# Attention over 16 heads: the 32-row layout of query and key parts by transfers between places of SBUF instead of TensorE products and ScalarE copies

## The chip, the cores and the metric

One NeuronCore of a Trainium2 chip runs the whole program. Its engines work side by side and meet by semaphores: TensorE (PE, products into the eight banks of PSUM), VectorE (DVE), ScalarE (ACT), GpSimd (POOL), and SyncE (SP), which here only hands out DMA transfers. The metric is the device time of one execution in microseconds: 1390.07 as the median of three runs (1386.63 to 1391.84).

## The reference

Four layers follow one another on two sequences of 1024 tokens of width 128. The change touches only the attention of the last layer; the layers ahead of it are a gated recurrence, a mixture of 16 experts, and a recurrence with GELU of 1024 steps, and behind it come 8 experts. The attention, cut to what matters:

```python
Q = (hs @ q_w + q_b).reshape(B, S, H, HD).transpose(0, 2, 1, 3)      # H = 16, HD = 8
K = (hs @ k_w + k_b).reshape(B, S, H, KPH).transpose(0, 2, 1, 3)     # KPH = 4
V = (hs @ v_w + v_b).reshape(B, S, H, KPH).transpose(0, 2, 1, 3)
scores = jnp.einsum('bhsk,bhtk->bhst', Q[..., :KPH], K) / math.sqrt(KPH)
attn = jax.nn.softmax(scores, axis=-1)
ao = jnp.einsum('bhst,bhtv->bhsv', attn, V)
```

A head's query and key have only four numbers each, but every head has a full 1024 x 1024 matrix of scores.

## The kernel before

**Parts and terms.** q and k are computed in float32 for all heads (`d_qk`, 64 rows of q and 64 of k by 2048 tokens) and split into `PARTS` = 3 bfloat16 parts whose sum is the float32 number (`d_part`): a cast, a subtraction, a cast, a subtraction, a cast for each chunk of 512 tokens. VectorE splits batch 0 (L1481 to 1488), GpSimd batch 1 (L1284 to 1292). A product of two float32 numbers is made of six products of parts (`TERMS`), so a head needs 6 x 4 = 24 rows of the contraction, and three more rows (from `MAX_ROW` = 24) take off the row maximum: the key side holds -1 there, the query side the three parts of the maximum.

**The 32-row layout.** `d_rows` holds for each of `GROUPS` = 8 groups (a batch and four heads) and each side (0 query, 1 key) 4 heads x 32 rows by 1024 tokens. Each head's row k of term t is a copy of one row of one part. `spread(i)` makes one half (512 tokens) of one side of one group: on TensorE three products with 0/1 selection matrices `d_sel` (L1361 to 1372), on ScalarE a copy from PSUM into `d_rows`, for the key side with a bias column that puts in the -1 (L1233 to 1240). There are 32 such layouts. The first four (group 0) come ahead of the loop; `spread_at(t)` puts the others at t = 0 to 20, one at each, and at t = 21, 23, ... 33.

**The loop.** The order of work is written out by hand. A group has two halves of the queries, a half has `UNITS` = 16 units, so there are 256 units. At step t TensorE makes the `scores` of unit t (two products of 32 rows with 512 keys), VectorE takes their `maximum`, and `LAG` = 21 units later TensorE makes the scores again with the maximum taken off (`weights`), ScalarE takes their exponential, and three units on `values` sums them up. `q_and_max` builds the query rows with the maximum once per half. While a unit has no `values`, TensorE gets an `idle_product` (`lull`), whose result is not used. Scores share two pairs of PSUM banks (`take_pair`); layouts, query rows and weights share three (`take_slot`).

**The queue of SP.** In the attention SP only loads the first weights of the experts that follow (L1204 to 1209). The constants of the attention are loaded in the GELU recurrence after its first segment (L748 to 755), `d_sel` (768 KB) among them.

Of the kernel before, what the change touches and what calls it, by code (L numbers as in the profile page):

```python
# [8 lines left out]
BF16 = mybir.dt.bfloat16  # L9
# [103 lines left out]
def build(nc, a, out):  # L113
    ctx = ExitStack()
    with ctx:
        def sb(name, shape, dt=F32):
            return ctx.enter_context(nc.sbuf_tensor(name, shape, dt))

        def sem(name):
            return ctx.enter_context(nc.semaphore(name))  # L120

        banks = ctx.enter_context(nc.psum_tensor("banks", [P, 8, 512], F32))
        ps = [banks[:, i, :] for i in range(8)]
        m = {
            "x": sb("x", [P, NT, D]), "xn": sb("xn", [P, NT, D]), "xT": sb("xT", [P, B * T]),
            "stats": sb("stats", [P, NT, 6]), "small": sb("small", [P, 4, NT]),
            "ident": sb("ident", [P, P]), "banks": banks,
        }
        m["att"] = {
            "wqk": sb("d_wqk", [P, P]), "wv": sb("d_wv", [P, LAT]), "wo": sb("d_wo", [LAT, D]), "col": sb("d_col", [P, 3]),  # L130
            "vb": sb("d_vb", [P, LAT]), "sel": sb("d_sel", [P, NHG, 2, PARTS, P], BF16), "idb": sb("d_idb", [P, P], BF16),
            "ld_c": sem("d_ldc"),
        }
        g = {"ld_x": [sem(f"ld_x{i}") for i in range(NC)], "ld_id": sem("ld_id")}
        with ExitStack() as own:
            gated_recurrence(nc, own, a, m, g, ps)
        with ExitStack() as both:
            m["wt"] = both.enter_context(nc.sbuf_tensor("wt", [P, WR, 3, D], F32))
            m["comb"] = both.enter_context(nc.sbuf_tensor("comb", [P, NT, E0], F32))
            with ExitStack() as own:  # L140
                grouped_experts(nc, own, a, m, ps)
            with ExitStack() as own:
                gelu_recurrence(nc, own, a, m, ps)
        with ExitStack() as own:
            attention_experts(nc, own, a, m, ps, out)
# [492 lines left out]
def gelu_recurrence(nc, own, a, m, ps):  # L638
# [93 lines left out]
    with nc.Block() as block:  # L732
        @block.sync
        def _(sp):
            for k, name in enumerate(("AT", "BT", "CT")):
                sp.dma_start(wABC[:, k, :], a[name]).then_inc(ld_a, 16)
            for k, name in enumerate(("gamma", "beta")):
                sp.dma_start(gb[:, k, :], a[name].rearrange("(o e) -> o e", o=1).broadcast_to([P, D])).then_inc(ld_a, 16)
            w = a["moe0"][0:E0].rearrange("(f k) r c -> k f r c", k=WR)
            for c in range(SEGS - 1):  # L740
                for f in range(E0 // WR):
                    for j in range(WR):


                        sp.wait_ge(down_ps, c * (4 * E0) + f * (4 * WR) + 4 * (j + 1))
                        sp.dma_start(wt[:, j].rearrange("p m c -> p (m c)"),
                                     w[j, f:f + 1].rearrange("o r c -> r (o c)")).then_inc(ld_w[j], 16)
                if c == 0:  # L748
                    att = m["att"]
                    for dst, name in (("wqk", "wqk"), ("wv", "wv1"), ("wo", "wo1"), ("idb", "identb")):  # L750
                        sp.dma_start(att[dst][:], a[name]).then_inc(att["ld_c"], 16)
                    for k, name in enumerate(("bqk", "ob1", "rows")):
                        sp.dma_start(att["col"][:, k:k + 1], a[name].rearrange("(p o) -> p o", o=1)).then_inc(att["ld_c"], 16)
                    sp.dma_start(att["vb"][:], a["vb1"].rearrange("(o e) -> o e", o=1).broadcast_to([P, LAT])).then_inc(att["ld_c"], 16)
                    sp.dma_start(att["sel"][:].rearrange("p g s k c -> p (g s k c)"), a["sel"]).then_inc(att["ld_c"], 16)

        @block.scalar
        def _(act):
# [298 lines left out]
NE = 16  # L1057
EXP_BANKS = 3
NM = 2 * PARTS - 1
ATT_LOADS = 16 * 9  # L1060
T_END = ALL_UNITS + LAG + PV_LAG


def selections():

    import numpy as np
    sel = np.zeros((2, H3, KPH, NHG, 2, PARTS, HG, 32), np.float32)
    for h in range(H3):
        for t, parts in enumerate(TERMS):
            for side in range(2):  # L1070
                for k in range(KPH):
                    sel[side, h, k, h // HG, side, parts[side], h % HG, t * KPH + k] = 1
    return sel.reshape(P, NHG * 2 * PARTS * P)


SPREADS = [(n, side, h) for n in range(GROUPS) for side in (1, 0) for h in range(2)]


def half_of(unit):
# [5 lines left out]
def values_at(unit):  # L1085

    g, u = (unit - PV_LAG) // UNITS, (unit - PV_LAG) % UNITS
    if not 0 <= g < HALVES:
        return []
    return [(UNITS // 2 * g + u // 2, u % 2)]  # L1090


def lull(t):

    return LAG <= t < ALL_UNITS and not values_at(t - LAG)


def turn_at(t):
# [23 lines left out]

def slot_uses():

    spreads, rows, exps, n = {}, {}, {}, 0
    for i in range(4):
        spreads[i] = n
        n += 1
    for t in range(ALL_UNITS + LAG):
        i = spread_at(t)  # L1130
        if i:
            spreads[i] = n
            n += 1
        unit = t - LAG
        if rows_at(unit) is not None:
            rows[rows_at(unit)] = n
            n += 1
        if unit >= 0:
            for j in range(2):
                exps[2 * unit + j] = n  # L1140
                n += 1
    return spreads, rows, exps


def spread_at(t):

    i = 4 + t if t < LAG else 4 + LAG + (t - LAG) // 2 if (t - LAG) % 2 == 0 else 0
    return i if i < len(SPREADS) else 0


def attention(nc, own, a, m, ps, e):
# [11 lines left out]
    sb, sem = scoped(nc, own)  # L1163
    x, xn, xT, stats, small, ident = (m[k] for k in ("x", "xn", "xT", "stats", "small", "ident"))
    banks, mla = m["banks"], e["mla"]
    wqk, wv, wo, col, vb, sel, idb = (m["att"][k] for k in ("wqk", "wv", "wo", "col", "vb", "sel", "idb"))
    ld_c = m["att"]["ld_c"]
    NORMED = seg_tiles(SEGS - 1)
    CHUNKS = (0, 2, 1, 3)
# [2 lines left out]
    part = sb("d_part", [P, PARTS, B * T], BF16)  # L1172
    vall = sb("d_vall", [P, GROUPS, TB, HG, KPH])
    vs = sb("d_vs", [P, 2, TB, HG, 32])
    rows = sb("d_rows", [P, 2, GROUPS, T], BF16)
    qm = sb("d_qm", [P, 2, CH], BF16)
    mx = sb("d_mx", [P, 2, 2, 4, HG])
    mtop = sb("d_mtop", [P, 2, 4, HG])
# [10 lines left out]
    pair_ps, pair_out, slot_ps, slot_out = (sem("d_" + n) for n in ("pair_ps", "pair_out", "slot_ps", "slot_out"))  # L1189
    pv, ot_done, aoT_ps, aoT_done, mla_ps, fin = (sem("d_" + n) for n in ("pv", "ot", "aoT_ps", "aoT", "mla_ps", "fin"))  # L1190
    turn_ps = sem("d_turn_ps")
    SPREAD, QROWS, EXPS = slot_uses()
    PAIR, TURN = pair_uses()

    def slot(n):
# [5 lines left out]
    with nc.Block() as block:  # L1201
        @block.sync
        def _(sp):
            w = a["moe1"].rearrange("(f k) r c -> k f r c", k=2)  # L1204
            for k in range(2):
                sp.dma_start(e["wt"][:, k].rearrange("p m c -> p (m c)"), w[k, 0]).then_inc(e["ld_w"][k], 16)
# [5 lines left out]
        def _(act):  # L1212
# [17 lines left out]
                q_and_k(q)  # L1230
            nc.scalar.preload_act_table(ACT.Exp)

            def spread(i):  # L1233
                n, side, h = SPREADS[i]
                act.wait_ge(slot_ps, SPREAD[i] + 1)
                dst = rows[:, side, n, CH * h:CH * h + CH]
                if side:
                    nc.scalar.activation(dst, slot(SPREAD[i])[:], ACT.Identity, bias=col[:, 2:3]).then_inc(slot_out, 1)
                else:
                    nc.scalar.copy(dst, slot(SPREAD[i])[:]).then_inc(slot_out, 1)  # L1240

            def q_rows(g):
                act.wait_ge(slot_ps, QROWS[g] + 1)
                nc.scalar.copy(qm[:, g % 2, :], slot(QROWS[g])[:]).then_inc(slot_out, 1)
# [10 lines left out]
                    act.wait_ge(turn_ps, g - 1)  # L1255
                nc.scalar.copy(ot[:, g % 2, :], ps[7][:]).then_inc(ot_done, 1)  # L1256

            for i in range(4):
                spread(i)
            for t in range(ALL_UNITS + LAG):  # L1260
                if spread_at(t):
                    spread(spread_at(t))
                unit = t - LAG
                if rows_at(unit) is not None:
                    q_rows(rows_at(unit))
# [61 lines left out]
        def _(pe):  # L1327
# [30 lines left out]
                if n >= 2:  # L1358
                    pe.wait_ge(pair_out, n - 1)

            def spread(i):  # L1361
                n, side, h = SPREADS[i]
                c = (n // NHG) * T + CH * h
                take_slot(SPREAD[i])
                if SPREADS[i - 1][0] == NHG - 1 and n == NHG:
                    pe.wait_ge(split_b, PARTS * NC // B)
                for k in range(PARTS):
                    if i < 4:
                        pe.wait_ge(split, PARTS * (c // CH) + k + 1)
                    mm = nc.tensor.matmul(slot(SPREAD[i])[:], sel[:, n % NHG, side, k, :], part[:, k, c:c + CH],  # L1370
                                          start=(k == 0), stop=(k == PARTS - 1))
                mm.then_inc(slot_ps, 1)

            def idle_product(bank):

                nc.tensor.matmul(bank[:], idb[:], rows[:, 1, 0, 0:CH], start=True, stop=True)

            def scores(unit):
                g, n, qh, u = half_of(unit)
# [2 lines left out]
                take_pair(use)  # L1382
                if lull(unit):
                    idle_product(ps[pair(use)])
                if u == 0 and qh == 0:
                    pe.wait_ge(slot_out, SPREAD[4 * n + 3] + 1)
                at = CH * qh + P * tile
                for j in range(2):
                    r = 32 * (2 * heads + j)
# [50 lines left out]
                    mm = nc.tensor.transpose(ps[pair(TURN[g])][:, P * i:P * i + P], ot[:, g % 2, P * i:P * i + P], ident[:])  # L1440
                mm.then_inc(turn_ps, 1)

            for i in range(4):
                spread(i)
            pe.wait_ge(v_done, B)
            for t in range(T_END):
                unit = t - LAG
# [1 line left out]
                    turn_outputs(turn_at(t))  # L1449
                elif t < ALL_UNITS:  # L1450
                    scores(t)
                if spread_at(t):
                    spread(spread_at(t))
                if rows_at(unit) is not None:
                    q_and_max(rows_at(unit))
                if 0 <= unit < ALL_UNITS:
# [303 lines left out]
```

## Time and profile before

| | |
|---|---|
| median of three runs | 1390.07 us (1386.63 to 1391.84) |
| the profiled execution's own time | 1389.21 us |
| its span | 1387.4 us |
| instructions | 32694 |
| TensorE busy | 1318.5 us (95%) |
| VectorE busy | 870.5 us (63%) |
| ScalarE busy | 772.9 us (56%) |
| GpSimd busy | 78.0 us (6%) |
| SP's DMA queue (q1) | 18144 packets, 18.56 MB |

The profile is of one execution. Busy times are sums over the span, which has stages with different limits; the attention runs from 884.8 us to about 1256 us. Times in the sections below are counted from the start of the span. "PEclk" is the clock that was granted to TensorE, 1.00 for 2.4 GHz and 0.50 for 1.2 GHz.

### The profile page before, as it was taken

The page shows a single profiled execution, that of the slowest core. Times are in us where ns is not written, and L with a number is a line of the kernel's source. Part 1 is how long each engine was busy: PE and PEld are TensorE (multiplying, and loading weights), DVE is VectorE, ACT ScalarE, POOL GpSimd, SP SyncE. Part 2 cuts the span into 40 slices and gives each one's busy share as a digit, 9 for nine tenths or more (in the row PEclk, how much of TensorE's full clock was granted, in tenths as well). Part 3 has the DMA queues.
Part 4 walks back from the last instruction along what each step waited for, and adds up shares of the span by engine and source line. Part 5 has one row for each costly group of instructions (what it writes and reads, how often), then busy time and mean ns, then how long its engine had stood idle before and what let it go on. Part 6 is the DMA issues. An engine that isn't in the chain of part 4 may idle for free. (4 is left out here: it accounts for less than half of the span.)

```text
span 1387.4 us, 32694 instructions
## 1 busy us (share of the span) xinstructions
PE 1318.5 (95%) x12246; PEld 847.2 (61%) x12246; DVE 870.5 (63%) x2801; ACT 772.9 (56%) x3893; POOL 78.0 (6%) x130
## 2 busy tenths in 40 slices
PE   5798799999999999999999999799999999999998
PEld 3565467888788887888866666423333333336776
DVE  5894974555555554555544442788999999933333
ACT  3101123555555555555555555368989898994333
POOL 0360000000000000000000000310000000000000
PEclk9899999999999999999999999899999999998999
DMA  2001021001000000000000000000000000000001
GB/s 54 0 1 35 13 60 40 20 25 53 19 19 24 20 25 13 25 25 24 3 2 2 2 2 2 16 1 1 2 1 2 1 1 2 1 2 8 15 20 34
DMA packets 19128, 21.35 MB, mean 15 GB/s; under 512 B 3800, under 2 KB 17696, under 8 KB 18976
## 3 DMA queue, kind: packets, MB, share of 16 engines
q1 hardware_dynamic: 18144, 18.56, 4.7%
q8 instruction: 93, 1.52, 0.5%
q10 hardware_dynamic: 832, 0.79, 0.2%
q14 instruction: 59, 0.48, 0.1%
HBM read 18.29 MB, written 1.05 MB: 14 GB/s over the span
## 5 line engine op out<-in xcount | busy, mean ns | idle before, releaser
L794 PE MATMUL banks<-c_fill,c_A 128*128 128x320 f16 (+1 forms) x1760 | 422.4, 282 | 0.0
L1003 DVE TENSOR_TENSOR c_h<-c_hall,c_h 128x2 f16<-128x2 f32 x1024 | 164.1, 160 | 328.1 <-ACT c_hall L769 328.1
L767 ACT ACTIVATE c_h<-banks 128x2 f16<-128x2 f32 x1024 | 176.4, 172 | 278.8 <-PE banks L842 274.4
L1504 DVE TENSOR_REDUCE d_mx<-banks 128x2 f32<-128x1024 f32 x256 | 295.9, 1215 | 9.7 <-PE banks L1390 7.5
L1250 ACT ACTIVATE d_ex<-banks 128x512 f32<-128x512 f32 x512 | 269.2, 604 | 20.9 <-PE banks L1417 17.3
L845 PE MATMUL banks<-c_h,c_A 128*128 128x2 f16 x1024 | 181.7, 177 | 0.0
L809 PE MATMUL banks<-xT,wt 128*128 128x128 f32 x768 | 179.1, 315 | 0.0
L837 PE MATMUL banks<-c_h,c_A 128*128 128x2 f16 x1024 | 178.5, 174 | 0.0
L769 ACT ACTIVATE c_hall<-banks 128x2 f32<-128x2 f32 x1024 | 177.2, 173 | 0.0
L1430 PE MATMUL banks<-d_ex,d_vs 128*32 128x256 f32 x2048 | 163.2, 391 | 10.2 <-ACT d_ot L1256 10.1
L771 ACT ACTIVATE c_hq<-banks 128x2 f16<-128x2 f32 x1023 | 171.2, 167 | 0.0
L842 PE MATMUL banks<-c_hq,c_A 128*128 128x2 f16 x1023 | 170.9, 167 | 0.0
L838 PE MATMUL banks<-c_h,c_A 128*128 128x2 f16 x1024 | 167.1, 163 | 0.0
L794 PEld LDWEIGHTS banks<-c_fill,c_A 128*128 128x128 f16 x1760 | 158.7, 102 | 0.0
L837 PEld LDWEIGHTS banks<-c_h,c_A 128*128 128x128 f16 x1024 | 97.9, 96 | 68.5 <-ACT c_h L767 51.6
L845 PEld LDWEIGHTS banks<-c_h,c_A 128*128 128x128 f16 x1024 | 97.9, 96 | 38.8
L809 PEld LDWEIGHTS banks<-xT,wt 128*128 128x128 f32 x768 | 119.3, 195 | 0.0
L1417 PE MATMUL banks<-d_qm,d_rows 32*128 32x512 bf16 x512 | 116.9, 381 | 0.2 <-ACT d_ex L1250 0.2
L842 PEld LDWEIGHTS banks<-c_hq,c_A 128*128 128x128 f16 x1023 | 97.6, 95 | 28.5
L1390 PE MATMUL banks<-d_rows 32*128 32x512 bf16 x512 | 99.1, 384 | 3.0 <-ACT d_rows L1240 0.8
L838 PEld LDWEIGHTS banks<-c_h,c_A 128*128 128x128 f16 x1024 | 100.6, 98 | 0.0
L1430 PEld LDWEIGHTS banks<-d_ex,d_vs 128*32 128x32 f32 x2048 | 40.9, 108 | 81.7 <-issue 60.8
(251 smaller groups left out, 1715.9 us busy)
## 6 DMA issues: line engine op xcount, KB each, us to landing
wt<-in_moe SPq DMA_DIRECT2D x64, 192.0 KB, 2.4
e_wt<-in_moe SPq DMA_DIRECT2D x8, 256.0 KB, 2.7
x<-in_x SPq DMA_DIRECT2D x4, 256.0 KB, 4.3
out_dram<-x SPq DMA_DIRECT2D x4, 256.0 KB, 2.3
d_sel<-in_sel SPq DMA_DIRECT2D x1, 768.0 KB, 5.8
wo_rep<-in_WoT ACTq DMA_DIRECT2D x8, 64.0 KB, 5.0
b_wsh<-in_moe SPq DMA_DIRECT2D x2, 192.0 KB, 3.1
ident<-in_ident ACTq DMA_DIRECT2D x1, 64.0 KB, 2.5
```

The costliest lines, as they stand in the source:

```text
L767: nc.scalar.activation(h1[:, s, :], guess(s), ACT.Gelu, scale=1.0 / ZSCALE).then_inc(h1_done, 1)
L769: nc.scalar.activation(hall[:, :, t], full(s), ACT.Gelu, scale=1.0 / ZSCALE).then_inc(hf_done, 1)
L771: nc.scalar.activation(hq[:, s, :], full(s), ACT.Gelu, scale=1.0 / ZSCALE).then_inc(hq_done, 1)
L794: nc.tensor.matmul(ps[6 - 2 * (s // HALF)][:, P:P + n], A12[:, 0, :], fill[:, 0:n], start=False, stop=True, skip_group_check=True)
L809: nc.tensor.matmul(ps[2 * bool(up) + i // 2][:, P * (i % 2):P * (i % 2) + P], wt[:, u % WR, int(bool(up)), :], xT[:, t:t + P], start=True, ...
L837: nc.tensor.matmul(z, A12[:, 1, :], h1[:, prev, :], start=False, stop=True, skip_group_check=True)
L838: nc.tensor.matmul(z, A12[:, 0, :], h1[:, prev, :], start=False, stop=True, skip_group_check=True)
L842: nc.tensor.matmul(guess(s), A12[:, 0, :], (hq if t else h1)[:, prev, :], start=False, stop=True, skip_group_check=True).then_inc(guess_ps, 1)
L845: nc.tensor.matmul(z, A12[:, 0, :], h2[:, prev, :], start=False, stop=True, skip_group_check=True).then_inc(z_ps, 1)
L1250: nc.scalar.activation(ex[:, op % NE, :], slot(EXPS[op])[:], ACT.Exp, scale=0.5).then_inc(slot_out, 1)
L1430: mm = nc.tensor.matmul(ps[7][32 * hh:32 * hh + 32, c:c + 256], vs[:, n % 2, tt, hh, :], ex[:, (HG * k + hh) % NE, c:c + 256], start=(tt = ...
L1504: nc.vector.tensor_reduce(mx[:, g % 2, kh, tile, 2 * heads:2 * heads + 2], banks[:, pair(use):pair(use) + 2, :], AX, ALU.max).then_inc(pai ...
```

## The change

The layout is made by DMA. For each group, side, term and head, SP issues one transfer of four partitions from `d_part` to `d_rows`: 48 for a group with 1024 tokens each (2 KB a partition), and for group 0 two times 48 with 512 tokens. In group 0 they follow the splits part by part; from group 2 on SP waits until group n - 2 has landed, and at group 4 for the splits of batch 1. The scores of a group wait for all of its transfers. Two semaphores count them by turns. `d_sel`, the selection matrices, `spread` and its places in the order are gone; `d_rows` is now allocated ahead of all layers, and its rows 24 to 31 of each head (0 on the query side, -1 on the key side) are loaded once in the GELU recurrence by four transfers of 256 KB. `lull` is now true in the first 21 units too, where two idle products stand in each unit, and the idle product reads `d_part`. The loads of the experts' first weights come behind the 432 transfers.

```diff
-            "vb": sb("d_vb", [P, LAT]), "sel": sb("d_sel", [P, NHG, 2, PARTS, P], BF16), "idb": sb("d_idb", [P, P], BF16),
+            "vb": sb("d_vb", [P, LAT]), "rows": sb("d_rows", [P, 2, GROUPS, T], BF16), "idb": sb("d_idb", [P, P], BF16),
...
-                    for k, name in enumerate(("bqk", "ob1", "rows")):
+                    for k, name in enumerate(("bqk", "ob1")):
...
-                    sp.dma_start(att["sel"][:].rearrange("p g s k c -> p (g s k c)"), a["sel"]).then_inc(att["ld_c"], 16)
+                    for h in range(HG):
+                        sp.dma_start(att["rows"][32 * h + MAX_ROW:32 * h + 32].rearrange("p s n t -> p (s n t)"),
+                                     a["rows"]).then_inc(att["ld_c"], 16)
...
-ATT_LOADS = 16 * 9
+ATT_LOADS = 16 * 11
...
 def lull(t):
 
-    return LAG <= t < ALL_UNITS and not values_at(t - LAG)
+    return t < ALL_UNITS and not values_at(t - LAG)
...
-    SPREAD, QROWS, EXPS = slot_uses()
+    QROWS, EXPS = slot_uses()
+    rows_in = [sem(f"d_rows_in{k}") for k in range(2)]
+    ROWS_IN = 16 * 2 * HG * len(TERMS)
...
         @block.sync
         def _(sp):
+            def copy_rows(n, h, side, term, wide):
+                k = TERMS[term][side]
+                at = T * (n // NHG) + CH * h
+                for g in range(HG):
+                    to, src = 32 * g + KPH * term, LAT * side + KPH * (HG * (n % NHG) + g)
+                    sp.dma_start(rows[to:to + KPH, side, n, CH * h:CH * h + wide],
+                                 part[src:src + KPH, k, at:at + wide]).then_inc(rows_in[n % 2], 16)
+
+            for n in range(GROUPS):
+                if n >= 2:
+                    sp.wait_ge(rows_in[n % 2], ROWS_IN * (n // 2 + (n % 2 == 0)))
+                for h in range(2 if n == 0 else 1):
+                    for k in range(PARTS):
+                        if n == 0:
+                            sp.wait_ge(split, PARTS * h + k + 1)
+                        if n == NHG and h == 0 and k == 0:
+                            sp.wait_ge(split_b, PARTS * NC // B)
+                        for side in (1, 0):
+                            for term in range(len(TERMS)):
+                                if TERMS[term][side] == k:
+                                    copy_rows(n, h, side, term, CH if n == 0 else T)
...
-            for i in range(4):
-                spread(i)
             for t in range(ALL_UNITS + LAG):
-                if spread_at(t):
-                    spread(spread_at(t))
...
                 if lull(unit):
                     idle_product(ps[pair(use)])
+                    if unit < LAG:
+                        idle_product(ps[pair(use)])
                 if u == 0 and qh == 0:
-                    pe.wait_ge(slot_out, SPREAD[4 * n + 3] + 1)
+                    pe.wait_ge(rows_in[n % 2], ROWS_IN * (n // 2 + 1 + (n % 2 == 0)))
...
-            for i in range(4):
-                spread(i)
+            pe.wait_ge(split, 1)
             pe.wait_ge(v_done, B)
             for t in range(T_END):
...
-                if spread_at(t):
-                    spread(spread_at(t))
...
+        "rows": np.repeat([0, -1], GROUPS * T)[None].repeat(32 - MAX_ROW, 0).astype(mb.dt.np(mb.dt.bfloat16)),
```

## Rows read from the trace of the kernel before

**Rows 1.** The page's slices: VectorE's busy tenths in 40 equal slices of the span.
```profile
DVE  5894974555555554555544442788999999933333
```

**Rows 2.** Stage table: start:end, length, busy us (instructions), PEclk, DMA share, GB/s; second, ScalarE's L1250 alone.
```profile
1040.00:1080.00 40.00, 38.22 (x414) 12.24 (x406) 38.35 (x39) 35.94 (x70) 2.61 (x11) 1.00 0.01 2
961.00:1200.00 239.00, 204.98 (x389) 1.00 0.01 2
```

**Rows 3.** Timeline of VectorE: start, us, what, count, idle time before and its releaser.
```profile
890.96 0.41 DVE L1485 CAST d_part<-d_qk 128x512 bf16<-128x512 f32 x1
...
900.14 1.26 DVE L1485 CAST d_part<-d_qk 128x512 bf16<-128x512 f32 x1
...
904.34 19.32 DVE L1504 TENSOR_REDUCE d_mx<-banks 128x2 f32<-128x1024 f32 x17 [1.74 <-PE banks L1390]
```

**Rows 4.** Timeline of ScalarE: exponentials of units 0 and 14, a layout copy between.
```profile
929.50 1.07 ACT L1250 ACTIVATE d_ex<-banks 128x512 f32<-128x512 f32 x2
...
938.59 0.69 ACT L1238 ACTIVATE d_rows<-banks,d_col 128x512 bf16<-128x512 f32 x1 [0.65 <-PE banks L1370]
...
951.87 5.36 ACT L1250 ACTIVATE d_ex<-banks 128x512 f32<-128x512 f32 x10
```

**Rows 5.** Timeline of TensorE, first score of the ramp and its units.
```profile
903.91 0.39 PE L1390 MATMUL banks<-d_rows 32*128 32x512 bf16 x2 [0.77 <-ACT d_rows L1240]
904.23 0.82 PE L1370 MATMUL banks<-d_part,d_sel 128*128 128x512 bf16 x3
904.99 0.39 PE L1390 MATMUL banks<-d_rows 32*128 32x512 bf16 x2
...
927.42 0.38 PE L1376 MATMUL banks<-d_rows,d_idb 128*128 128x512 bf16 x1
927.74 0.39 PE L1390 MATMUL banks<-d_rows 32*128 32x512 bf16 x2
```

**Rows 6.** Timelines of SP's and ScalarE's DMA queues: issues.
```profile
2.68 5.06 ACTq L209 DMA_DIRECT2D wo_rep<-in_WoT  x8
110.69 0.33 SPq L424 DMA_DIRECT2D b_rw<-in_router  x1
330.76 0.43 SPq L751 DMA_DIRECT2D d_wqk<-in_wqk  x1
...
334.83 0.43 SPq L755 DMA_DIRECT2D d_sel<-in_sel  x1
339.32 318.29 SPq L746 DMA_DIRECT2D wt<-in_moe  x32
...
886.57 0.38 SPq L1209 DMA_DIRECT2D e_b<-in_b  x1
887.00 0.50 SPq L1209 DMA_DIRECT2D e_rb<-in_rb  x1
```

**Rows 7.** DMA issues: count, KB each, us from issue to landing.
```profile
d_wqk<-in_wqk SPq DMA_DIRECT2D x1, 64.0 KB, 2.1
d_col<-in_rows SPq DMA_DIRECT2D x1, 0.5 KB, 2.4
d_sel<-in_sel SPq DMA_DIRECT2D x1, 768.0 KB, 5.8
```

**Rows 8.** Timeline of GpSimd: its last split.
```profile
901.18 0.69 POOL L1288 CAST d_part<-d_qk 128x512 bf16<-128x512 f32 x1
```

**Rows 9.** Timeline of TensorE: first use of the experts' weights.
```profile
1263.14 3.65 PE L1618 MATMUL banks<-d_mla,e_wt 128*128 128x512 f32 x4
```

**Rows 10.** Stage table around the start of the attention (busy: PE, PEld, DVE, ACT, POOL).
```profile
880.90:884.80 3.90, 0.00 (x0) 0.01 (x1) 3.14 (x14) 0.00 (x0) 0.02 (x1) 0.50 0.00 0
884.80:891.10 6.30, 6.28 (x16) 3.62 (x16) 5.75 (x27) 2.44 (x4) 2.68 (x2) 0.50 0.28 88
```

**Rows 11.** The line of the scores from 1170 us on: ns min/median/max, first and last start.
```profile
L1390 PE MATMUL banks<-d_rows x86: 374/384/385, 1170.8 to 1222.4; 32*128 32x512 bf16 x86
```

**Rows 12.** The page's DMA queues: packets, MB, share of 16 engines.
```profile
q1 hardware_dynamic: 18144, 18.56, 4.7%
```

More of the change, by code:

```diff
@@ L129, in build @@
         m["att"] = {
-            "wqk": sb("d_wqk", [P, P]), "wv": sb("d_wv", [P, LAT]), "wo": sb("d_wo", [LAT, D]), "col": sb("d_col", [P, 3]),
-            "vb": sb("d_vb", [P, LAT]), "sel": sb("d_sel", [P, NHG, 2, PARTS, P], BF16), "idb": sb("d_idb", [P, P], BF16),
+            "wqk": sb("d_wqk", [P, P]), "wv": sb("d_wv", [P, LAT]), "wo": sb("d_wo", [LAT, D]), "col": sb("d_col", [P, 2]),
+            "vb": sb("d_vb", [P, LAT]), "rows": sb("d_rows", [P, 2, GROUPS, T], BF16), "idb": sb("d_idb", [P, P], BF16),
             "ld_c": sem("d_ldc"),
@@ L1059 @@
 NM = 2 * PARTS - 1
-ATT_LOADS = 16 * 9
+ATT_LOADS = 16 * 11
 T_END = ALL_UNITS + LAG + PV_LAG
[L1064 to L1076, printed above, removed]
 def half_of(unit):
@@ L1123, in slot_uses @@
 def slot_uses():
-    spreads, rows, exps, n = {}, {}, {}, 0
-    for i in range(4):
-        spreads[i] = n
-        n += 1
+    rows, exps, n = {}, {}, 0
     for t in range(ALL_UNITS + LAG):
[L1130 to L1133, printed above, removed]
         unit = t - LAG
@@ L1141, in slot_uses @@
                 n += 1
[L1142 to L1148, printed above, removed]
+    return rows, exps
 def attention(nc, own, a, m, ps, e):
@@ L1165, in attention @@
     banks, mla = m["banks"], e["mla"]
-    wqk, wv, wo, col, vb, sel, idb = (m["att"][k] for k in ("wqk", "wv", "wo", "col", "vb", "sel", "idb"))
+    wqk, wv, wo, col, vb, rows, idb = (m["att"][k] for k in ("wqk", "wv", "wo", "col", "vb", "rows", "idb"))
     ld_c = m["att"]["ld_c"]
@@ L1174, in attention @@
     vs = sb("d_vs", [P, 2, TB, HG, 32])
-    rows = sb("d_rows", [P, 2, GROUPS, T], BF16)
     qm = sb("d_qm", [P, 2, CH], BF16)
@@ L1231, in _ @@
             nc.scalar.preload_act_table(ACT.Exp)
[L1233 to L1240, printed above, removed]
             def q_rows(g):
@@ L1359, in take_pair @@
                     pe.wait_ge(pair_out, n - 1)
[L1361 to L1372, printed above, removed]
             def idle_product(bank):
-                nc.tensor.matmul(bank[:], idb[:], rows[:, 1, 0, 0:CH], start=True, stop=True)
+                nc.tensor.matmul(bank[:], idb[:], part[:, 0, 0:CH], start=True, stop=True)
             def scores(unit):
@@ L1441, in turn_outputs @@
                 mm.then_inc(turn_ps, 1)
-            for i in range(4):
-                spread(i)
+            pe.wait_ge(split, 1)
             pe.wait_ge(v_done, B)
@@ L1740 @@
         "wv1": i["L1_ffn_v_w"], "vb1": i["L1_ffn_v_b"], "wo1": i["L1_ffn_o_w"][:LAT], "ob1": i["L1_ffn_o_b"],
-        "sel": selections().astype(mb.dt.np(mb.dt.bfloat16)), "identb": np.eye(128).astype(mb.dt.np(mb.dt.bfloat16)),
-        "rows": -np.tile(np.isin(np.arange(32), MAX_ROW + np.arange(PARTS)), HG).astype(np.float32),
+        "identb": np.eye(128).astype(mb.dt.np(mb.dt.bfloat16)),
+        "rows": np.repeat([0, -1], GROUPS * T)[None].repeat(32 - MAX_ROW, 0).astype(mb.dt.np(mb.dt.bfloat16)),
         "moe1": np.concatenate([i["L1_ffn_w1"], i["L1_ffn_w2"].reshape(8, 2, 128, 128).transpose(0, 2, 1, 3).reshape(8, 128, 256)], axis=2),
```

## The prediction

> **What bounds the kernel now.** I read the slices of the page first [rows 1]; the attention is the stretch near the right in which VectorE stands at 9 tenths, ahead of the final 3s. The stage table [rows 2] says how tight it is: in 40 us of the steady part TensorE is busy for 38.2, VectorE for 38.4 and ScalarE for 35.9, so no single engine has much left, and a unit goes by every 239 us / (389 / 2 exponentials) = 1.229 us. Before that lies a ramp of LAG = 21 units in which only the maxima run: the VectorE timeline [rows 3] shows the first maximum at 904.34 and 17 maxima in 19.32 us, 1.136 us each with no idle time, and the ScalarE timeline [rows 4] shows the first exponential at 929.50, 25.2 us after the first maximum. What matters for this change lies ahead of the ramp. The first split of q and k is done at 890.96 + 0.41 = 891.4, the last of the first batch at 900.14 + 1.26 = 901.4 [rows 3], and the first score product runs at 903.91, released by ScalarE's fourth copy into the 32-row layout [rows 5]. So today the layout of group 0 costs 12.5 us from the first split, of which 10 are the splits themselves. Everything after it, to the end of the kernel, hangs on that first score.
>
> **What the change adds: 432 transfers on one queue.** A group is 2 sides x 4 heads x 6 terms = 48 transfers of 4 partitions; group 0 is cut in two halves, so 96, then 7 x 48 = 336. SP hands them out one after another and waits between them for nothing that is late (the splits of the second half, done at 901.4, are wanted only at transfer 49). Their cost is thus the pitch of the queue, start to start. No SBUF to SBUF transfer and none of 4 partitions is in the trace, so I bound it by the nearest rows [rows 6]. Nine constant loads went out between 330.76 and 334.83, eight pitches of 0.51 us on average, and both the first (512 bytes a row) and the last (6 KB a row) kept the queue busy for 0.43. The nearest in shape is the second bias of the experts, 8 rows of 512 bytes: 0.38 busy, and 0.43 to the next. The shortest busy time is 0.33, the longest pitch 5.06 / 8 = 0.63 (ScalarE's queue, 16 partitions each). I take 0.47, midway between the series and the row that is nearest in shape, since size hardly moves it, and keep 0.33 and 0.63 as ends. Landing takes 2.1 to 2.4 us from the issue, and that is paid once, since loads issued 0.5 us apart all landed in that time [rows 7].
>
> Group 0 then is whole at 891.4 + 96 x 0.47 + 2.1 = 938.6, where today the first score runs at 903.91: **+34.7 us**. The scores wait for all 96, and behind that wait on TensorE stands the whole unit loop; VectorE and ScalarE have nothing else to do. At the ends: 891.4 + 31.7 + 2.1 = 925.2 (+21.3) and 891.4 + 60.5 + 2.4 = 954.3 (+50.4).
>
> Later groups are hidden at that pitch. Group 1 is handed out in 48 x 0.47 = 22.6 us, so it lands at about 961.2; unit 32 wants it 25.2 + 11 x 1.229 = 38.7 us after the first score, at 977.3. Each further group gains 39.3 - 22.6 = 16.7 us of slack. GpSimd's splits of batch 1 end at 901.18 + 0.69 = 901.9 [rows 8], long before group 4. The first loads of the experts' weights stood at the head of SP's queue and now stand behind the 432, at 891.4 + 203 = 1094; TensorE wants them at 1263.14 [rows 9]: nothing. This cover holds up to a pitch of 38.7 / 48 = 0.81 us.
>
> The preloads of the constant rows add two issues (11 loads for 9) and 1 MB in 8-row pieces in place of the 768 KB of the selection matrix. SP was idle from 335.3 to 339.3 there [rows 6], and the weights loaded from 339.3 on are for the next segment: four buffers in turn, a load every 318.29 / 32 = 9.9 us, so about 40 us ahead of their use. Even a landing of 17 us instead of 5.8 [rows 7], for 4/3 of the bytes on half as many engines, is covered. Nothing.
>
> **The clock.** After the last product of the recurrence the granted clock is 0.50 from 880.9 and stays there until 891.1, although TensorE works from 884.8 on [rows 10]. So an idle TensorE lost half its clock, and 6.3 us of work went by before it was back. In the changed kernel it waits from about 905 to 938.6, with two filling products ahead of the wait, so the same happens inside the ramp. A ramp unit is then two fillers (0.21 + 0.32) and a pair of scores (0.32) by the steps of the ramp [rows 5], 0.85 us at full clock and 1.7 at half, against VectorE's 1.136. Over 6.3 us that is 3.7 units x 0.56 = **+2.1 us** (bounds 0 and 3). From then on the ramp is VectorE's, as before.
>
> **What the change removes.** 32 layouts, each three products on TensorE (0.76 us from 904.23 to 904.99 [rows 5]) and a copy of 0.69 or so on ScalarE [rows 4]. The first four are replaced above. The next 21 lie in the ramp, whose pitch is VectorE's 1.136 against TensorE's 1.08 per unit of scores and layout [rows 3, 5]: their going brings little (0 to 1.3 us, the ramp's 25.2 against 21 x 1.136 = 23.9; I take 0). The last seven stand in units 0, 2, ... 12 of the loop proper, and there they are on the path: ScalarE, which has no idle time elsewhere in these units to speak of, stands 0.65 us ahead of the copy, waiting for the three products [rows 4]. From the first exponential (929.50) to that of unit 14 (951.87) it is 22.4 us; 14 units at 1.229 are 17.2: **-5.2 us** (bounds -4.5 and -6.5 with the ramp's part). What is late next there is the usual balance of the steady part. TensorE and ScalarE are relieved nowhere else, as no layout is made after unit 12.
>
> **Sum**: 34.7 + 2.1 - 5.2 = +31.6 on the profiled 1389.2 gives 1420.8; the profiled run lies 0.9 us under the median of the runs, 1390.07. I say 1421. Ends: 21.3 + 1 - 6.5 = +15.8 (1405) and 50.4 + 3 - 4.5 = +48.9 (1438).
>
> **Rivals.** (a) *The issue is cheap*: a transfer between two places of SBUF needs no address in HBM, and if SP hands out such four-row pieces at 0.05 us, the pitch no longer counts. Then group 0 waits for its last splits: 901.4 + 8 x 0.05 + 2.1 = 903.9, the first score is where it was, the clock doesn't fall, and 5.2 us are won: 1384. It decides from 96 p < 13.5 - 2.1 + 5.2 - 2.1, about p = 0.15. Against it: not one of the rows lies under 0.33, whatever its size. Even so it stays inside 0.5%, unless the ramp's 1.3 us come too.
>
> (b) *The queue becomes the bound of the stage*: the transfers don't overlap, because four rows fall on few DMA engines and each closes with its own semaphore write. Past 0.81 us a group the scores wait at each group. At 1.0 us the last group lands at 891.4 + 432 + 2.1 = 1325.5, and unit 224 runs today at 1222.4 - 31 x 1.229 = 1184.3 [rows 11]: +141, 1530. Against it: nine loads 0.5 us apart all landed in about 2 us, so they did overlap [rows 7], and a packet of 1 KB on average took 0.047 x 16 x 1387.4 / 18144 = 57 ns [rows 12], so 2 KB on one engine in each 0.47 us is a quarter of what it can do.
>
> The Trainium skill (DMA: Bandwidth & Descriptors, section "Why a DMA increments its semaphore by 16 and not by 1") says that a four-row transfer runs on four engines, always the lowest ones, and that the issuing sequencer itself writes the twelve counts that are missing; no row here shows four rows, and the load of eight rows was no dearer than the others. The same page ("Anatomy of one DMA") gives every transfer a fixed 2.0 us or so; were that paid one after another, the estimate by the page would be 96 x 2.0 = 192 us for group 0 alone, but it also calls it completion latency, and by that the overlapping landings agree.
>
> (c) *The pitch is that of the dearest row*, 0.63, for the writes of the missing counts or a full queue: 1438, the top of the likeliest case's own range.
>
> (d) *The preloads disturb the recurrence*: 1 MB on 8 engines beside the weight loads; cover 40 us. Its price would be what the landing lies past that cover, 0 to 5 us, which the range holds.
>
> **Chances.** Forecast with (c) and (d), +16 to +50: 0.83. (b), above that: 0.07. A pitch between 0.15 and 0.33, faster than all rows, +1 to +15: 0.05. (a): 0.05. Half a per cent (7 us) is about what can be told from no change. Slower by more than that: 0.83 + 0.07 + most of 0.05 = 0.93; within it 0.05; faster 0.02. The range 1403 to 1443 leaves out (a), (b) and the tails of the rest.
>
> **What would show it.** In the profile after: a first score near 939 and an idle TensorE and VectorE of some 34 us ahead of it, released by a DMA into d_rows; SP's d_rows issues at 0.47 us each over about 203 us; no wait for d_rows at units 32, 64 and so on; the granted clock at 0.5 in the wait and in the first 6 us of the ramp; units 0 to 13 in about 17.2 us. I am wrong if the pitch is under 0.33 or over 0.63, if the first score waits less than 20 us longer, or if the scores wait again at a later group.

## The result, and the profile after

The changed kernel takes 1443.62 us (median of four runs, 1437.87 to 1454.63) where the kernel before takes 1389.68: ratio 1.0399, 95% interval 1.0372 to 1.0426. It is slower by 54 us. The profiled execution is the fastest of the four, 1437.87 us with a span of 1436.1. The direction and the mechanism were forecast; the size was not, and the median lies 0.6 us above the range.

The line of SP's queue in the profile after, then what TensorE waits for (who waited for whom: total us, times, longest):

```profile
891.81 269.20 SPq L1184 DMA_DIRECT2D d_rows<-d_part  x432
1161.06 0.92 SPq L1203 DMA_DIRECT2D e_wt<-in_moe  x2
```

```profile
PE banks L1363 <- DMA d_rows<-d_part: 49.5, 1, 49.5
```

432 transfers go out in 269.2 us, 0.623 us each, and TensorE waits for them exactly once, for 49.5 us. The first line answers [rows 6]. The timeline of TensorE shows where that wait stands; the line to set against it is the first of [rows 5]:

```profile
902.29 1.01 PE L1347 MATMUL banks<-d_part,d_idb 128*128 128x512 bf16 x2 [2.64 <-DVE d_vall L1462]
952.83 0.60 PE L1363 MATMUL banks<-d_rows 32*128 32x512 bf16 x2 [49.53 <-DMA d_rows<-d_part]
953.37 1.03 PE L1347 MATMUL banks<-d_part,d_idb 128*128 128x512 bf16 x2
954.34 0.61 PE L1363 MATMUL banks<-d_rows 32*128 32x512 bf16 x2
```

The first score runs at 952.83 for 903.91. Then two fillers (idle products) take 1.03 us and a pair of scores 0.61, and a unit of the ramp comes every 1.51 us (952.83 to 954.34). VectorE and ScalarE, to be set against [rows 3] and [rows 4]:

```profile
953.48 1.23 DVE L1474 TENSOR_REDUCE d_mx<-banks 128x2 f32<-128x1024 f32 x1 [51.34 <-PE banks L1363]
954.98 1.23 DVE L1474 TENSOR_REDUCE d_mx<-banks 128x2 f32<-128x1024 f32 x1 [0.28 <-PE banks L1363]
```

```profile
985.52 1.09 ACT L1238 ACTIVATE d_ex<-banks 128x512 f32<-128x512 f32 x2 [1.87 <-PE banks L1390]
...
1002.15 5.35 ACT L1238 ACTIVATE d_ex<-banks 128x512 f32<-128x512 f32 x10
```

Each maximum now waits 0.28 us for its scores, where 17 of them followed one another without a gap. The stage table gives the reason (columns: start:end, length, busy us of PE, PEld, DVE, ACT, POOL, granted clock, DMA share, GB/s):

```profile
903.00:908.00 5.00, 0.30 (x1) 0.00 (x0) 0.00 (x0) 0.00 (x0) 4.46 (x3) 0.50 0.02 7
908.00:952.80 44.80, 0.00 (x0) 0.00 (x0) 0.00 (x0) 0.00 (x0) 0.00 (x0) 0.50 0.02 7
958.00:970.00 12.00, 12.00 (x33) 1.81 (x33) 9.79 (x8) 0.00 (x0) 0.00 (x0) 0.50 0.05 13
970.00:981.00 11.00, 11.00 (x32) 1.70 (x30) 9.05 (x9) 0.00 (x0) 1.22 (x5) 0.50 0.05 13
981.00:985.00 4.00, 4.00 (x17) 1.19 (x15) 2.80 (x3) 0.59 (x1) 0.00 (x0) 0.65 0.05 13
985.00:1003.00 18.00, 17.45 (x168) 5.56 (x167) 17.72 (x18) 16.08 (x31) 1.40 (x6) 1.00 0.05 15
```

The granted clock is 0.50 (1.2 GHz) not for the wait and 6 us, but for the wait and the 31 us behind it, nearly the whole ramp (the 0.65 of the last line but one puts its return near 983.8), although TensorE is busy in all of these 31 us.

The difference of the two profiled spans, 48.7 us, put together from these lines:

| from | to | before | after | difference |
|---|---|---|---|---|
| start | first maximum | 904.34 | 953.48 | +49.1 (0.8 of it from stages that the change doesn't touch) |
| first maximum | first exponential | 25.2 | 32.0 | +6.9 |
| first exponential | unit 14 | 22.4 | 16.6 | -5.7 |
| unit 14 | last copy of outputs (1247.8, 1298.1) | 295.9 | 295.9 | 0.0 |
| last copy of outputs | end | 139.6 | 138.0 | -1.6 |

The last row isn't a gain of the change: two of its variants below (group 0 in one piece, and 30 late fillers) take 139.6 and 139.7 us there. The router's products run in it at a granted clock of 0.50 in the kernel before and of 0.61 on average in the changed one.

### The profile page after: what moved, and what is told of

Read it like the earlier page. It is cut to its first block and busy times, and to the rows that moved or that the text cites. A ratio compares the mean times of both kernels' runs of the same rounds, so it can differ in the third digit from the quotient of the medians.

```text
span 1436.1 us, 32984 instructions
## 1 busy us (share of the span) xinstructions
PE 1316.0 (92%) x12192; PEld 841.6 (59%) x12192; DVE 870.0 (61%) x2801; ACT 755.0 (53%) x3861; POOL 78.2 (5%) x130
## 3 DMA queue, kind: packets, MB, share of 16 engines
q8 instruction: 92, 1.51, 0.4%
## 5 line engine op out<-in xcount | busy, mean ns | idle before, releaser
L1363 PE MATMUL banks<-d_rows 32*128 32x512 bf16 x512 | 103.5, 401 | 51.8 <-DMA d_rows<-d_part 49.5
L1363 PEld LDWEIGHTS banks<-d_rows 32*128 32x128 bf16 x512 | 24.3, 91 | 162.2 <-DVE d_mx L1474 58.1
```

## The experiments

**1. What one issue costs.** Theory: something in the kind of transfer makes it 0.58 us of queue time where I had taken 0.43. The probes run on the kernel before, whose SP has nothing to do in the attention.

```diff
+            for i in range(12):
+                sp.dma_start(pb[0:4, CH * i:CH * i + CH], part[0:4, 0, 0:CH]).then_inc(probe[0], 16)
+            sp.wait_ge(probe[0], 16 * 12)
...
+            for i in range(12):
+                sp.dma_start(pb[0:4, CH * i:CH * i + CH], a["sel"][0:4, 0:CH]).then_inc(probe[5], 16)
```

> The kernel before, with 90 more transfers at the head of SP's queue in the attention, eight shapes in turn, each series waited for. Nothing uses what they write; the rest of the kernel is untouched and should take its 1390 us. Question: what makes a transfer of the changed kernel take 0.577 us of SP (pitch 0.623) where I had put 0.43 (0.47). Theory A (few rows: the queue itself makes the counts that fewer than 16 rows leave open): 4 rows and 1 row about 0.58 busy whatever the source, 8 rows a little less or the same, 16 and 128 rows 0.43. Theory B (both ends in SBUF): all SBUF to SBUF series 0.58 at any number of rows, both series from HBM 0.43. Theory C (the queue is full, no shape matters in a long series): every series starts near 0.43 and rises towards 0.6 within its 12 transfers.

Measured, one line of the code each (ns of one issue, min/median/max). In order: SBUF to SBUF with 4 rows of 1 KB, of 2 KB, 8 rows, 16 rows, 128 rows, 1 row; from HBM with 4 rows and with 128:

```profile
L1208 SPq DMA_DIRECT2D d_pb<-d_part x12: 577/577/769, 900.7 to 907.8; - x12
L1211 SPq DMA_DIRECT2D d_pb<-d_part x6: 577/577/577, 909.5 to 912.6; - x6
L1214 SPq DMA_DIRECT2D d_pb<-d_part x12: 624/624/638, 914.5 to 921.8; - x12
L1217 SPq DMA_DIRECT2D d_pb<-d_part x12: 557/589/1588, 923.6 to 930.5; - x12
L1220 SPq DMA_DIRECT2D d_pb<-d_part x12: 518/601/602, 933.3 to 940.3; - x12
L1229 SPq DMA_DIRECT2D d_pb<-d_part x12: 559/589/1106, 955.8 to 963.3; - x12
L1223 SPq DMA_DIRECT2D d_pb<-in_sel x12: 277/295/297, 942.4 to 946.1; - x12
L1226 SPq DMA_DIRECT2D d_pb<-in_sel x12: 358/432/548, 947.6 to 952.8; - x12
```

An issue's own 0.577 us and the 0.046 to the next one are the pitch of 0.623. The number of rows is not it (theory A falls): 1 row costs what 128 rows cost, 0.59 and 0.60. Nor do the series rise (theory C falls): the 4-row ones stay at 577. From SBUF to SBUF an issue is 0.58 to 0.62, from HBM 0.43 at 128 rows and only 0.30 at 4, where theory B had 0.43 for both. Is it the source in SBUF, or the pair?

> The kernel before with another 132 unused transfers in seven series on SP's queue; nothing else changed, about 1390 us. In the first probe series from SBUF to SBUF kept the queue busy for 0.58 to 0.62 us each at 1 to 128 rows, and series from HBM to SBUF for 0.30 at 4 rows and 0.43 at 128. Theory A (a source in SBUF costs more than one in HBM, wherever it goes): SBUF to HBM 0.55 to 0.62 at 4 rows and at 128; HBM to HBM 0.30 at 4 rows. Theory B (only the pair of two SBUF ends costs more): SBUF to HBM 0.30 at 4 rows, 0.43 at 128. HBM to SBUF with 16 rows, as many as engines: 0.30 if few descriptors are what makes it short. SBUF to SBUF with 256 bytes a row, with 2 rows, and with other partitions at the far end: 0.58 as before.

SBUF to HBM with 4 rows and with 128, HBM to HBM with 4 rows, HBM to SBUF with 16 rows, SBUF to SBUF with other partitions at the far end, with 256 bytes a row, with 2 rows:

```profile
L1209 SPq DMA_DIRECT2D scratch_hb<-d_part x12: 247/295/675, 900.6 to 905.1; - x12
L1212 SPq DMA_DIRECT2D scratch_hb<-d_part x12: 348/448/456, 906.4 to 911.7; - x12
L1215 SPq DMA_DIRECT2D scratch_hb<-in_sel x12: 558/559/683, 913.5 to 920.3; - x12
L1218 SPq DMA_DIRECT2D d_pb<-in_sel x12: 344/420/429, 922.1 to 927.1; - x12
L1221 SPq DMA_DIRECT2D d_pb<-d_part x12: 577/577/640, 928.9 to 935.8; - x12
L1224 SPq DMA_DIRECT2D d_pb<-d_part x12: 577/577/578, 937.5 to 944.4; - x12
L1227 SPq DMA_DIRECT2D d_pb<-d_part x48: 562/563/582, 945.9 to 974.8; - x48
```

The pair, and not only that of SBUF: HBM to HBM costs 0.56 too. In these fifteen series a transfer that crosses between the memories is issued in 0.30 (4 rows) or 0.42 to 0.45 (16 rows and more), one that stays on a side in 0.56 to 0.62. The three small series of 4 rows with 256 bytes, 1 KB and 2 KB all cost 0.577, so between places of SBUF the bytes don't count. But the pair of memories is not the whole rule, as loads from HBM in the kernel before show (the first is the 0.63 of [rows 6]):

```profile
L209 ACTq DMA_DIRECT2D wo_rep<-in_WoT x8: 582/611/611, 2.7 to 7.1; - x8
L751 SPq DMA_DIRECT2D d_idb<-in_identb x1: 580/580/580, 332.3 to 332.3; - x1
```

What else counts, and why the pair does, no run here shows.

The Trainium skill (DMA: Bandwidth & Descriptors, "Why a DMA increments its semaphore by 16 and not by 1") has the issuing sequencer write the counts that few rows leave open. These series show no price for it: 4 rows are cheaper than 128 across the memories and 0.02 us cheaper within SBUF.

**2. Is it the issuing that the first scores wait for?** Two ways to shorten it, one by a second queue, one by fewer issues for the same bytes.

```diff
+            first_group(sp, (1,))
...
             nc.scalar.preload_act_table(ACT.Exp)
+            first_group(act, (0,))
```

> The changed kernel, but the 48 query-side transfers of group 0 are issued by ScalarE's queue (idle then) and the 48 key-side ones by SP. Theory A (the first scores wait for the issuing, 0.62 us a transfer on each queue by itself): SP is through at 892 + 48 x 0.62 = 922, ScalarE starts at about 898.5 and is through at 928.5, first score near 930 instead of 953, 22 us less than the changed kernel, about 1420. Rival (the transfers themselves, four rows on four DMA engines, or a generator shared by both queues, set the pace): pitches double to 1.2 us while both run, first score near 950, total within 4 us of the changed kernel.

```diff
-                for h in range(2 if n == 0 else 1):
+                for h in range(1):
...
-                                    copy_rows(n, h, side, term, CH if n == 0 else T)
+                                    copy_rows(n, h, side, term, T)
```

> The changed kernel with group 0 made by 48 transfers of 1024 tokens (part k is sent when both chunks of batch 0 have it) instead of 96 of 512: half as many issues, later start (the first part of the second chunk, near 898.5). Theory A (each issue costs 0.62 us of SP whatever it moves): the last one is out at 898.5 + 48 x 0.62 = 928.5, first score near 930 for 953, total 22 to 23 us less than the changed kernel, near 1420. Rival (the bytes, 4 KB for each half, set the pace): the pitch goes up towards 1.2 us, first score near 950, total unchanged.

The first scores of the two kernels, from their timelines of TensorE (two queues, then one piece):

```profile
933.49 0.60 PE L1369 MATMUL banks<-d_rows 32*128 32x512 bf16 x2 [29.88 <-DMA d_rows<-d_part]
```

```profile
929.93 0.61 PE L1363 MATMUL banks<-d_rows 32*128 32x512 bf16 x2 [23.09 <-DMA d_rows<-d_part]
```

Both first scores come about where theory A has them: 933.5 (930 expected) and 929.9 (930). The totals are 1424.64 us (ratio 1.0256, 1.0238 to 1.0274) and 1414.06 (1.0175, 1.0155 to 1.0196), 19 and 30 us under the changed kernel. With one piece that is 7 more than the 23 us by which the first score is earlier; by the profiled spans (1414.7 and 1436.1) it is 21.4, and the rest is the spread of the changed kernel's runs, of which more below. With two queues the profiled spans (1422.7 and 1436.1) differ by only 13.4, though the first score is 19.3 earlier. ScalarE shows where the rest went (units 0 and 14):

```profile
967.27 1.08 ACT L1244 ACTIVATE d_ex<-banks 128x512 f32<-128x512 f32 x2 [2.96 <-PE banks L1396]
...
988.72 5.35 ACT L1244 ACTIVATE d_ex<-banks 128x512 f32<-128x512 f32 x10
```

The ramp takes 33.1 us for 32.0 and units 0 to 13 take 21.5 for 16.6, as the granted clock stays at 0.50 until 980.7, 47 us after the first score, in which TensorE is busy but for 0.3 us. The ramp has the same work as that of the changed kernel, where the clock was back after 31. Nor were the issues of the two queues quite independent:

```profile
L1181 ACTq DMA_DIRECT2D d_rows<-d_part x32: 584/706/745, 897.7 to 920.4; - x32
L1181 SPq DMA_DIRECT2D d_rows<-d_part x32: 577/694/886, 898.0 to 920.8; - x32
```

While both issue, each takes 0.70 us in place of 0.58. By the Trainium skill (DMA: Bandwidth & Descriptors, "Issuing engines are not separate DMA queues") a second engine saves only the sequencer's time, which it calls usually small beside the transfer. The trace agrees that this time is what is saved; paid 96 times in a row, it was nearly the whole wait.

**3. The clock in the ramp.** Theory: TensorE's clock, lost in the wait, makes the ramp slow. Rivals: the transfers beside it, or the second filler. First, TensorE is kept at work through the wait; then the fillers of the ramp are left out.

```diff
             pe.wait_ge(v_done, B)
+            for _ in range(230):
+                idle_product(ps[0])
             for t in range(T_END):
```

> The changed kernel with 230 more idle products on TensorE ahead of the first score (0.21 us each, about 49 us, as long as the wait for group 0), so that TensorE never stands still. Theory A (the ramp is slow, 1.507 us a unit for 1.136, because the clock fell to 0.50 in the wait and stayed there for the whole ramp): granted clock 1.00 from 893 on, first score unchanged near 952 to 954, first exponential 24 to 25 us after the first maximum for 32, total 7 us less than the profiled changed kernel, 1430 to 1432, and the runs lie closer together than the 17 us of the changed kernel. Rival (transfers into SBUF or the second idle product slow the ramp): the ramp stays near 1.5 us a unit, total unchanged.

```diff
-    return t < ALL_UNITS and not values_at(t - LAG)
+    return LAG <= t < ALL_UNITS and not values_at(t - LAG)
```

> The changed kernel without the two idle products in the units of the ramp. Theory A (at half clock the fillers themselves make the ramp: 1.03 us for two beside 0.61 for a pair of scores; without them VectorE sets it): first score unchanged near 953, ramp pitch 1.14 to 1.24 us for 1.507 although the clock is 0.50, first exponential 24 to 26 us after the first maximum for 32; but the clock must then come back in units 0 onwards, whose products at half clock take 2 us and more a unit, which costs 4 to 10 us. Total 1432 to 1446. Rival (the fillers bring the clock back; without them it stays low long into the loop): units 0 to 13 in over 30 us, total over 1450.

The timeline of TensorE in the first, and of VectorE and ScalarE in the second:

```profile
905.89 51.94 PE L1347 MATMUL banks<-d_part,d_idb 128*128 128x512 bf16 x232 [6.60 <-DVE d_vall L1464]
957.76 0.39 PE L1363 MATMUL banks<-d_rows 32*128 32x512 bf16 x2
```

```profile
954.43 19.32 DVE L1474 TENSOR_REDUCE d_mx<-banks 128x2 f32<-128x1024 f32 x17 [50.42 <-PE banks L1363]
```

```profile
979.54 1.08 ACT L1238 ACTIVATE d_ex<-banks 128x512 f32<-128x512 f32 x2 [2.32 <-PE banks L1390]
```

Kept at work, TensorE enters the ramp at full clock (1.00 from 909.4 on), and with the same transfers and the same fillers beside it the ramp takes 24.2 us (958.20 to 982.44) for 32.0. Both rivals fall. The first score was late, 957.8 for 953 expected, because the fillers themselves ran over: 232 took 51.9 us. The total, 1432.21 us (ratio 1.0302, 1.0282 to 1.0323), is nevertheless 11 us less than the changed kernel's median, and the four runs lie within 6 us. The profiled spans (1433.0 and 1436.1) differ by only 3: the first score is 4.9 later and the ramp 7.8 shorter.

Without fillers in the ramp, VectorE sets its pace again even at half clock (17 maxima in 19.32 us; 25.1 to the first exponential). But then the clock comes back only at 994.1, and units 0 to 13 take 22.0 us (979.54 to 1001.49) for 16.6: total 1441.2 us (1.0388, 1.0364 to 1.0412), 2 us under the changed kernel, inside the spread of either. The gain moved from one stage into the next, as theory A had it.

Why the clock stays away so long in the ramp I then tried to see with fillers only at the end of the wait, 30 and 54 of them, started when 72 of the 96 transfers have landed.

```diff
+            pe.wait_ge(rows_a, 16 * 72)
+            for _ in range(30):
+                idle_product(ps[0])
```

> The changed kernel with 30 idle products on TensorE once the first 72 of group 0's 96 transfers have landed (near 938), ahead of the first score. Theory A (some microseconds of unbroken work bring the clock back, as at 884.8 to 891.1 in the kernel before; in the ramp of the changed kernel TensorE has short gaps at each unit): the clock is back before 953, ramp 24 to 25 us for 32, total 1428 to 1433, and no wide spread of the runs. Rival (after a wait of 50 us the clock comes back only much later, whatever TensorE does): granted clock 0.50 on past 960, ramp over 28 us, total 1437 or more.

> As the kernel with 30 late idle products, but 54, so that they end at the moment when group 0 has landed and TensorE doesn't stand for 5.4 us again ahead of the first score. Theory A (with 30 the clock was back at 943.4 and was lost once more in that gap): granted clock 1.00 from 943 on without a break, ramp 24 to 25 us for 32, total 1429 to 1432. Rival (a ramp unit with its short gaps loses the clock by itself): clock back to 0.50 within the ramp, total 1436 or more.

Timelines of TensorE, with 30 and with 54:

```profile
938.78 8.99 PE L1348 MATMUL banks<-d_part,d_idb 128*128 128x512 bf16 x31 [38.91 <-DMA d_rows<-d_part]
953.20 0.61 PE L1364 MATMUL banks<-d_rows 32*128 32x512 bf16 x2 [5.43 <-DMA d_rows<-d_part]
```

```profile
937.79 13.94 PE L1348 MATMUL banks<-d_part,d_idb 128*128 128x512 bf16 x56 [40.22 <-DMA d_rows<-d_part]
952.60 0.39 PE L1364 MATMUL banks<-d_rows 32*128 32x512 bf16 x2 [0.87 <-DMA d_rows<-d_part]
...
954.31 0.61 PE L1348 MATMUL banks<-d_part,d_idb 128*128 128x512 bf16 x2 [0.46 <-DVE d_mx L1478]
954.85 0.60 PE L1364 MATMUL banks<-d_rows 32*128 32x512 bf16 x2
```

Theory A missed in both, and the short gaps that it puts into the ramp of the changed kernel are not there: TensorE is busy in all of it. With 30 the clock came back at 943.1, against the rival too, and was lost at 949.9, in the gap of 5.4 us: 1437.41 us (1.0349, 1.0333 to 1.0365). With 54 it was back at 941.2, survived the gap of 0.87, and fell at 954.9, when TensorE had only gaps of 0.87 and 0.46 us behind it; a pair of scores goes from 0.39 to 0.60 us between two units. It came back only at 999.3. The median is 1443.19 us (1.0353, 1.0297 to 1.0409), but one of the four runs took 1429.71, at a mean granted clock of 0.973 against 0.959 or 0.960 of the others. That run has no profile; its clock suggests that the late fillers work sometimes. A ramp with gaps of the same size, 0.42 to 0.47 us, kept its clock in the kernel with 230 fillers and in those of experiment 4, so the gaps of the ramp alone don't decide. What tells these cases apart I can't say.

**4. The two halves of the change apart.** The gain should come from the seven layouts behind the ramp, the loss from group 0 alone. So group 0 (and in one version group 1) is made as before and only the later groups by transfers.

```diff
+SPREADS = [(n, side, h) for n in range(BY_PE) for side in (1, 0) for h in range(2)]
...
+            sp.wait_ge(split, 2 * PARTS)
+            for n in range(BY_PE, GROUPS):
...
+                for side in (1, 0):
+                    for term in range(len(TERMS)):
+                        copy_rows(n, 0, side, term, T)
```

`BY_PE` is 2 in the first, 1 in the second.

> Layouts of groups 0 and 1 by TensorE and ScalarE as in the kernel before (four ahead of the loop, four in units 0 to 3 of the ramp), groups 2 to 7 by transfers (288, none wanted before unit 64), two idle products in ramp units 4 to 20. Theory A (the cost is all in group 0's wait and in the clock it loses, the gain is the seven layouts of units 0 to 12): first score near 904, units 0 to 13 in 16.6 to 17.2 us for 22.4, total 5 to 7 us under the kernel before, 1383 to 1385, ratio 0.995 to 0.996. Rival (432 small transfers beside the loop slow its steady part): pitch of a unit over 1.229, total 1390 or more.

> Only group 0 is laid out by TensorE and ScalarE, groups 1 to 7 by transfers (336), fillers in all 21 ramp units. Group 1 is wanted at unit 32, about 39 us after the first score, and its 48 transfers are out 30 us after the last split. Theory A (a group is hidden if its 48 x 0.62 us fit ahead of its first score): no wait for d_rows on TensorE, the same time as with two groups, 1381 to 1384. Rival (the transfers' landing is later than their issue suggests, or the full fillers from unit 0 on cost): a wait at unit 32, or a ramp over 25 us; 1386 or more.

The timelines of VectorE and of ScalarE in the second:

```profile
903.13 19.32 DVE L1529 TENSOR_REDUCE d_mx<-banks 128x2 f32<-128x1024 f32 x17 [1.65 <-PE banks L1415]
```

```profile
927.37 1.08 ACT L1272 ACTIVATE d_ex<-banks 128x512 f32<-128x512 f32 x2 [1.55 <-PE banks L1442]
...
943.91 5.35 ACT L1272 ACTIVATE d_ex<-banks 128x512 f32<-128x512 f32 x10
```

With two groups by products: 1382.45 us, ratio 0.9958 (0.9940 to 0.9975). With one: 1381.15 us, ratio 0.9950 (0.9936 to 0.9963). Both intervals lie under 1, and the two can't be told apart. With one group the ramp takes 24.2 us for 25.2, units 0 to 13 take 16.5 for 22.4, and no score waits for a transfer, though the queue is as slow as in the changed kernel: 48 x 0.62 = 30 us for group 1 stand against 38.7 until it is wanted. From 895 us to the ramp TensorE stands idle for 1.74 us at most, in either kernel, and the granted clock is 1.00 throughout.

## Why the prediction missed

**What bounds it, and the wait: right.** Everything hangs on the first score, and group 0's 96 transfers delay it; the later groups, the experts' weights (issued at 1161, wanted 1312 or later) and the preloads cost nothing; there was one wait in the whole stage.

**The pitch of the queue: this step was mis-sized.** I took 0.47 us and the trace has 0.623, so 96 x 0.15 = 14.7 us were missing. The landing was shorter than my 2.1 us, and the first score came at 952.8, not at 938.6. The fixed 2.0 us that the prediction takes from the Trainium skill (DMA: Bandwidth & Descriptors, "Anatomy of one DMA") is stated there for transfers issued from GpSimd. On SP's queue here the scores started about 1.2 us after the last pitch was over. The value was taken halfway between loads from HBM, because they were the nearest in shape; they differ in the two memories, which turned out to matter. It was inside the range, as rival (c) had it: 0.63 and 1438, which is what the profiled run took, but my argument for it (writes of the missing counts, a full queue) is refuted by the probes. That the profiled run met this end is partly luck: against its terms the first score came 1.5 us sooner (48.9 for 50.4), the clock cost 3.9 more (6.9 for 3), the removal brought 1.2 more and the end of the kernel 1.6. That rival (a) was argued from the kind of memory, towards a cheaper issue, makes it worse: the kind of memory matters, the other way. Two slips change nothing: in rival (a) 13.5 should be the 12.5 us of the first paragraph, which makes the threshold 0.14 us and not 0.15, and the lower end adds 1 us for the clock where its bound is 0.

**The clock: this step failed.** I charged 6.3 us at half clock, 2.1 us with a bound of 3, from the one place where the clock had come back soon [rows 10]. It stayed away for 31 us, nearly the whole ramp, and the ramp became 6.9 longer (7.8 longer than the 24.2 us of the same ramp at full clock). The unit at half clock was right in its parts (two fillers and a pair, 1.7 expected, 1.51 measured), its duration wasn't. It also made the time uncertain: the four runs of the changed kernel have spans of 1436.1, 1441.6, 1442.1 and 1452.9 us at mean granted clocks of 0.959, 0.956, 0.955 and 0.947, which is 118, 127, 130 and 154 us at half clock (twice the missing share of the span), so about 0.5 us are lost per microsecond. Only the first has a profile, so where the others lost more isn't shown. In the kernel with two queues the clock came back after 47 us in place of 31, and ramp and units 0 to 13 took 5.9 us more; two of the three runs lie 5.5 and 6.0 above the first. A range built on one return of the clock could not hold that; with it the median went 6 us above the profiled run, and just out of the range.

**The removal: right.** -5.2 was forecast for units 0 to 13, -5.7 measured, and -5.8 in the kernels of experiment 4; the ramp's own 0 to 1.3 us is 1.0 where the clock holds. Together that is 6.8 us, as much as the medians of the kernel before and of the version with one group are apart (1387.98 in the same comparison, and 1381.15). Their profiled spans (1387.4 and 1378.0) are 9.4 apart: 1.2 more lie ahead of the first maximum and 1.5 behind the last copy of outputs.

Summed with the measured terms: 34.7 + 14.7 for the pitch - 0.9 for the landing (1.2 us for 2.1) + 0.4 for a later first split = 48.9 to the first score; + 0.2 to the first maximum, whose scores run at half clock, + 6.9 - 5.7 - 1.6 at the end = 48.7, the difference of the spans.

## What to carry to other kernels

Count the issues, not the bytes: a stage that starts with many small transfers on one queue starts late by their number times the pitch, and the pitch should be read from a transfer with the same two memories, not only the same shape. Work moved to an idle queue is free only for what is wanted later; the first piece stays with the engines that make it in microseconds. A new wait of TensorE cost its length here, and then the stage behind it at half clock, for which one earlier return of the clock is no measure.

## What the runs showed of the hardware that I had not expected

- In the probes an issue on SP's queue takes 0.56 to 0.62 us when both ends lie in SBUF or both in HBM, 0.42 to 0.45 across the memories at 16 rows and more, and 0.30 at 4 rows; within SBUF, rows (1 to 128) and bytes (256 to 2048 a row) change it by 0.06 us at most. Some loads from HBM elsewhere in the kernel take 0.58 to 0.61.
- Two queues that issue at the same time slow each other from 0.58 to 0.70 us an issue.
- The granted clock stayed at 0.50 for 31 us in which TensorE was busy throughout by the profile, for 47 us in the same ramp of the kernel with two queues, and in the kernel with 54 late fillers it fell with no gap over 0.87 us behind it. The mean clock was not the same in all runs of one kernel (0.947 to 0.959 in the changed one).
